# Attention kernel: folded position weights, one fetch per tile, and the row maximum as the bias of ScalarE's exponential

**Profile.** One profiled execution on the slowest core, in us unless ns is written; L12 is line 12 of the kernel. 1 busy time (PEld: TensorE's weight loads), 2 busy tenths in 40 slices (PEclk: granted clock), 3 DMA queues, 4 the chain that ended last, 5 costly groups with the idle time before them and its releaser, 6 DMA issues.

```text
span 389.4 us, 7472 instructions
## 1 busy us (share of the span) xinstructions
PE 350.3 (90%) x2626; PEld 284.2 (73%) x2626; DVE 293.3 (75%) x877; ACT 211.9 (54%) x381; POOL 120.7 (31%) x93
## 2 busy tenths in 40 slices
PE   8799989598998999979697799999989899999995
PEld 7465878476767788757376477888869687998895
DVE  1778658679675889889978989899977897655433
ACT  2372444235524464465946569786785358674431
POOL 0322000025344384617475345745102400103000
PEclk9999999999999999999779999999999999999998
DMA  7900099999996299369900000000000000000000
GB/s 261 348 23 1 14 364 197 195 325 289 165 243 271 83 170 257 117 255 197 135 1 3 0 0 3 3 0 2 1 29 2 1 0 29 2 2 28 3 0 27
DMA packets 53618, 39.33 MB, mean 101 GB/s; under 512 B 36295, under 2 KB 46927, under 8 KB 53326
## 3 DMA queue, kind: packets, MB, share of 16 engines
q1 hardware_dynamic: 51940, 36.66, 40.0%
q10 hardware_dynamic: 1642, 2.21, 1.7%
HBM read 21.10 MB, written 17.73 MB: 100 GB/s over the span
## 4 chain that ended last, share of the span: by engine, by line
PE 51%; DVE 23%; DMA 9%; SPq 8%; issue 3%; ACT 2%; POOL 1%; DVEq 0%; ACTq 0%
PE ps L1336 12%; PE ps L1209 7%; PE ps L1142 4%; DMA vo_scratch<-RS 3%; SPq L445 3%; DMA outV<-in_wffn 3%; PE ps L1319 3%; PE ps L1320 3%; PE ps L1321 3%; DVE x L1010 3%; DVE sm L860 2%; SPq L399 2%; PE ps L1193 2%; DVE RF L745 2%; PE ps L1170 2%
## 5 line engine op out<-in xcount | busy, mean ns | idle before, releaser
L1336 PEld LDWEIGHTS ps<-RE 128*128 128x128 f32 x512 | 60.6, 192 | 5.2 <-ACT RE L710 1.7
L1336 PE MATMUL ps<-RE 128*128 128x128 f32 x512 | 62.3, 276 | 2.0 <-DVE x L1010 2.0
L710 ACT ACTIVATE RE<-ps,RL 128x512 f32<-128x512 f32 x64 | 43.7, 687 | 33.8 <-PE ps L1321 33.1
L504 POOL TENSOR_TENSOR RS<-RS,mx 128x1232 f32<-128x1232 f32 x16 | 35.9, 2249 | 84.1 <-DVE mx L855 84.0
L1010 DVE SCALAR_TENSOR_TENSOR x<-ps,RL,x 128x128 f32<-128x128 f32 x128 | 35.9, 344 | 19.1 <-PE ps L1336 18.6
L508 POOL TENSOR_TENSOR RS<-RS,fac 128x1232 f32<-128x1232 f32 x16 | 36.0, 2252 | 34.4 <-DVE fac L865 34.2
L1209 PE MATMUL ps<-outV,RT 128*128 128x128 f32 (+1 forms) x320 | 39.0, 277 | 3.6 <-DVE x L949 1.3
L1209 PEld LDWEIGHTS ps<-outV,RT 128*128 128x128 f32 (+1 forms) x320 | 37.2, 192 | 5.6 <-issue 4.1
L1142 PE MATMUL ps<-hr,hqs 64*128 64x108 f32 x512 | 33.6, 278 | 2.5 <-DVE RZ L807 2.0
L818 DVE TENSOR_TENSOR RS<-ps,RS 128x512 f32<-128x512 f32 (+1 forms) x48 | 27.2, 582 | 10.9 <-ACT hw L600 6.4
L1142 PEld LDWEIGHTS ps<-hr,hqs 64*128 64x128 f32 x512 | 30.6, 187 | 5.2 <-ACT RZ L594 2.3
(11 more groups left out here) (164 smaller groups left out, 734.6 us busy)
## 6 DMA issues: line engine op xcount, KB each, us to landing
pos_scratch<-RZ SPq DMA_DIRECT2D x32, 432.0 KB, 5.0
RS<-pos_scratch SPq DMA_DIRECT2D x64, 154.0 KB, 5.6
vo_scratch<-RS SPq DMA_DIRECT2D x4, 616.0 KB
outV<-vo_scratch SPq DMA_DIRECT2D x4, 576.0 KB, 5.5
RE<-in_ew SPq DMA_DIRECT2D x2, 1024.0 KB, 6.3
x<-in_x SPq DMA_DIRECT2D x4, 256.0 KB, 9.8
out<-x SPq DMA_DIRECT2D x4, 256.0 KB, 2.2
outV<-in_wffn SPq DMA_DIRECT2D x1, 768.0 KB, 12.4
```

Of the source, the lines that this page charges most:

```text
L504: nc.gpsimd.tensor_tensor(s_heads(t), s_heads(t), wide(mx, t), ALU.subtract).then_inc(sm_sub, 1)
L710: nc.scalar.activation(ehT[:, j % EHR, :], ps[:, e1_bank(g, k), :], ACT.Silu, bias=eb1[:, k:k + 1]).then_inc(eh_done, 1)
L1336: last = nc.tensor.matmul(ps[:, e2_bank(g, e), D * k:D * k + D], ehT[:, (2 * j + i) % EHR, P * k:P * k + P], ew2[:, 2 * e + i, :], start=( ...
```

**Timings so far.**

| | before |
|---|---|
| median of 3 runs | 394.01 us (391.11 to 395.56) |
| the profiled execution | 391.17 us, span 389.4 us |
| TensorE busy | 350.3 us (90%) |
| VectorE busy | 293.3 us (75%) |
| ScalarE busy | 211.9 us (54%) |
| GpSimd busy | 120.7 us (31%) |

**Computes.**

```python
head_r = (_pos_emb(rpos) @ Wr).reshape(-1, D_V, N_HEADS)
hq = (q @ Wq).reshape(Bq, Lq, D_K, N_HEADS)
hk = (k @ Wk).reshape(Bq, Lk, D_K, N_HEADS)
hv = (v @ Wv).reshape(Bq, Lk, D_V, N_HEADS)
attn = jnp.einsum('bidn,bjdn->bijn', hq, hk)
idx = Lq - 1 - jnp.arange(Lq)[:, None] + jnp.arange(Lk)[None, :]
b_full = jnp.einsum('bidn,jdn->bijn', hq, head_r)
attn = attn + jnp.take_along_axis(b_full, idx[None, :, :, None], axis=2)
attn = attn + jnp.einsum('bjdn,d->bjn', hk, ub_w)[:, None, :, :]
attn = attn + jnp.einsum('jdn,d->jn', head_r, vb_w)[idx][None]
attn = jnp.where(attn_mask[..., None], -INF, attn / jnp.sqrt(128))
attn = jax.nn.softmax(attn, axis=2)
out = jnp.einsum('bijn,bjdn->bidn', attn, hv) * jax.nn.sigmoid(q @ head_w)[:, :, None, :]
out = layernorm(out.reshape(Bq, Lq, -1) @ Wo + q)
x = x + out
# then: x += bit-linear FFN; x += gelu cross product with ctx; x += mixture of 8 experts (top 2)
```

**Patch.**

1. Folded weights. The per-head queries and their three-pass product with Wq are gone. Instead `a` makes the position heads, `h` multiplies them with Wq transposed into a table `G` (once for all groups), and `r` multiplies the normalised tokens with `G`, over 128 rows, two matmuls a unit in place of eight pairs by head. The two bias vectors enter through the last channel, which is free because the normalised tokens sum to zero; the extra rows of the mask matmul and their twelve small transfers go away.
2. Scores lie pairwise by head (`k j h`), so that one fetch of 616-byte runs brings a whole tile: 16 fetches in place of 64. The values' rows in DRAM are paired too.
3. GpSimd no longer subtracts over 128x1232; it multiplies the 128x16 maxima by -SCALE. ScalarE does 16 exponentials of 77 columns a tile, each with its head's maximum as bias.
4. All four engine orders are new; the prologue's jobs use 2 banks in place of 6.

```diff
 def mx_step(t):                                   # GpSimd
     pool.wait_ge(sm_max, t + 1)
-    nc.gpsimd.tensor_tensor(s_heads(t), s_heads(t), wide(mx, t), ALU.subtract).then_inc(sm_sub, 1)
+    if t >= SR:
+        pool.wait_ge(sm_exp, EX * (t - SR + 1))
+    nc.gpsimd.tensor_scalar(low[:, t % SR, :], mx[:, t % SR, :], -SCALE, None, ALU.mult).then_inc(sm_sub, 1)
...
-def ex_step(t):                                   # ScalarE
+def ex_step(n):
+    t, i = n
     act.wait_ge(sm_sub, t + 1)
-    nc.scalar.activation(s_tile(t), s_tile(t), ACT.Exp, scale=SCALE).then_inc(sm_exp, 1)
+    for m in range(NH // EX * i, NH // EX * (i + 1)):
+        row = s_heads(t)[:, m // 2, m % 2, :]
+        last = nc.scalar.activation(row, row, ACT.Exp, bias=low[:, t % SR, m:m + 1], scale=SCALE)
+    last.then_inc(sm_exp, 1)
...
 def h_step(n):                                    # TensorE
...
-        nc.tensor.matmul(bank, wqh[:, cols], q_hi_, start=True, stop=False)
-        nc.tensor.matmul(bank, wqh[:, cols], q_lo_, start=False, stop=False)
-        last = nc.tensor.matmul(bank, wql[:, cols], q_hi_, start=False, stop=True)
+    for i in range(2):
+        last = nc.tensor.matmul(ps[:, pair_bank(("h", n), i), 0:RHALF], wqT[halfrows(i), k, :], hr[halfrows(i), ring_of[source], k % 2, :],
+                                start=True, stop=True)
...
 def r_step(n):                                    # TensorE
...
-    for m in range(UH // 2):
-        for i in range(2):
-            rows = slice(DK * i, DK * i + DK)
-            last = nc.tensor.matmul(ps[:, pair_bank(("r", n), i), WIN * m:WIN * m + WIN], hqs[rows, u % 2, m, s, :],
-                                    hr[rows, 4 * u + m, w0:w0 + WIN], start=True, stop=True)
+    for i in range(2):
+        k0 = UH // 2 * u + UH // 4 * i
+        last = nc.tensor.matmul(ps[:, pair_bank(("r", n), i), 0:UH // 2 * WIN], qTf[:, NBLK * (g % 2) + s, :],
+                                G[:, k0:k0 + UH // 4, w0:w0 + WIN, :], start=True, stop=True)
...
 def ri_step(n):                                   # SyncE
-    g, s = n
+    g, b = n
...
-        for b in range(B):
-            skewed = bass.AP(block.tensor, block.offset + b * BLK * UNITS * UROW + BLK - 1, [[UNITS * UROW - 1, BLK], [WIN, NH], [1, J]])
-            sp.dma_start(s_heads(GT * g + b)[BLK * s:BLK * s + BLK], skewed).then_inc(in_pos[g], 16)
+    skewed = bass.AP(posd.tensor, posd.offset + t * BASE + 2 + 2 * (BLK - 1), [[STEP, P], [2 * WIN, PAIRS], [1, 2 * J]])
+    sp.dma_start(view(s_tile(t), 2 * J), skewed).then_inc(in_pos[t % RING], 16)
```

More of the change, by code:

```diff
@@ L42 @@
 UROW = UH * WIN
+STEP = 1792
+BASE = P * STEP + 2048
 SLOTS = 4
@@ L45 @@
 LAG = 2
-SEL = 3 * B
-MROWS = J + SEL
+EX = 2
 SCALE = float(D) ** -0.5
@@ new lines @@
+r0.1.0 h0.0 h0.1 j17 j18 r0.0.1 j19 a0.2 h0.2 j20 j21 r0.1.1 h0.3 j22 j23 a0.3 kw0 q0 r0.0.2 j25 j27 h0.4 ub0 j29 h0.5 qn2 r0.1.2 h0.6 j31 h0.7 r0.0.3
+q1 r0.1.3 qs3 r1.0.0 r1.1.0 qw0 v0.0 r1.0.1 r1.1.1 v0.1 c0 v1.0 mx0 v1.1 c1 v2.0 c2 r1.0.2 v2.1 mx1 r1.1.2 v3.0 nm0 v3.1 mx2 r1.0.3 c3 r1.1.3 nm1
+r2.0.0 r2.1.0 r2.0.1 q2 qn3 r2.1.1 mx3 nm2 pv0 c4 mx4 c5 mx5 pv1 r2.0.2 c6 r2.1.2 mx6 pv2 nm3 c7 r2.0.3 r2.1.3 nm4 q3 mx7 nm5 r3.0.0 pv3 nm6 ya0 c8
+nm7 mx8 c9 r3.1.0 yn0 pv4 r3.0.1 fs0 mx9 pv5 fq0 r3.1.1 nm8 r3.0.2 pv6 r3.1.2 nm9 fg0 pv7 fg1 r3.0.3 fg2 r3.1.3 fg3 pv8 c10 fd0 mx10 c11 fd1 mx11 fd2
@@ new lines @@
+c12 fd3 gs0 nm10 gn0 pv9 c13 ya1 mx12 mx13 nm11 c14 go0 rs0 mx14 rn0 yn1 c15 nm12 pv10 fs1 mx15 rl0 fq1 rw0 pv11 nm13 fg4 fg5 pv12 fg6 rb0 n0.0 fg7
+fd4 n0.1 fd5 fd6 fd7 gs1 n0.2 ya2 gn1 nm14 pv13 n0.3 yn2 nm15 go1 rs1 fs2 rn1 pv14 n0.4 fq2 n0.5 rl1 fg8 rw1 n0.6 pv15 fg9 rb1 fg10 n0.7 fg11 fd8 n1.0
+fd9 fd10 n1.1 fd11 gs2 ya3 gn2 n1.2 yn3 n1.3 go2 rs2 fs3 n1.4 rn2 n1.5 fq3 n1.6 rl2 n1.7 rw2 fg12 fg13 fg14 rb2 n2.0 fg15 fd12 fd13 fd14 fd15 gs3 n2.1
+gn3 n2.2 n2.3 go3 rs3 n2.4 rn3 n2.5 n2.6 rl3 rw3 n2.7 rb3 n3.0 n3.1 n3.2 n3.3 n3.4 n3.5 n3.6 n3.7
@@ new lines @@
+c14 go0 pu10 pv10 pt11 rn0 c15 pu11 rh0 m0.0 m0.1 rl0 m0.2 pt12 m0.3 pv11 m0.4 pu12 fq1 m0.5 fg4 pv12 rw0 fg5 n0.0 pt13 fg6 m0.6 ft4 rb0 fg7 m0.7 ft5
+fd4 m0.8 n0.1 ft6 fd5 m0.9 ft7 fd6 pu13 fd7 n0.2 m0.10 pv13 n0.3 gn1 gh1 pt14 n0.4 go1 pu14 m0.11 pv14 m0.12 pt15 m0.13 pu15 rn1 n0.5 m0.14 rh1 m0.15
+rl1 fq2 m1.0 fg8 n0.6 m1.1 fg9 pv15 rw1 m1.2 rb1 fg10 ft8 m1.3 n0.7 fg11 ft9 m1.4 fd8 n1.0 m1.5 ft10 fd9 n1.1 fd10 ft11 m1.6 fd11 m1.7 n1.2 m1.8 gn2
+m1.9 gh2 n1.3 m1.10 go2 n1.4 m1.11 m1.12 n1.5 rn2 m1.13 rh2 m1.14 n1.6 m1.15 rl2 fq3 n1.7 fg12 m2.0 m2.1 m2.2 fg13 n2.0 rw2 fg14 m2.3 m2.4 rb2 m2.5
@@ L148, in build @@
         keyl = sb("keyl", [P, B * NJG], F32R)
-        mov = sb("mov", [MROWS, NJG], BF16)
-        stat = sb("stat", [MROWS, T, P], BF16)
+        mov = sb("mov", [J, NJG], BF16)
+        stat = sb("stat", [J, T, P], BF16)
         ctxT = sb("ctxT", [P, BJ])
@@ L170, in build @@
         mx = sb("mx", [P, SR, NH])
+        low = sb("low", [P, SR, NH])
         sm = sb("sm", [P, SR, NH])
@@ L183, in build @@
         hdq = sb("hdq", [P, T])
-        with nc.sbuf_tensor("wqh", [P, NH * DK], F32R) as wqh, nc.sbuf_tensor("wql", [P, NH * DK], F32R) as wql:
-            pass
[L187 to L192, removed]
+        xq = sb("xq", [P, GT, D], BF16)
+        RF = sb("RF", [P, 3 * 1024])
+        with nc.sbuf_tensor("G", [P, NH * RPOS], F32) as G_, nc.sbuf_tensor("RZ", [P, SLOTS * UROW + 3 * GT * P], F32) as RZ:
+            pass
+        RL = sb("RL", [P, 4160])
         ew1_hi = sb("ew1_hi", [P, E * HID], F32R)
@@ L212, in build @@
         at[0] = 0
-        wr, wqT, wq = cut(RS, 1024), view(cut(RS, 1024), D), cut(RS, 1024)
-        table = cut(RS, RPOS)
+        wqU = view(cut(RS, 1024), D)
+        wr, wqT = RF[:, 0:1024], view(RF[:, 1024:2048], D)
         at[0] = RING // 2 * NJ
         vo = cut(RS, 2 * NH * D).rearrange("p (b n m) -> p b n m", b=2, m=D)
+        at[0] = RING // 2 * NJ
+        hkT = view(cut(RS, PAIRS * BJ), BJ)
+        hr = cut(RS, 4 * RHALF).rearrange("p (s i c) -> p s i c", s=2, i=2)
+        at[0] = RING // 2 * NJ + 2 * NH * D
+        table = cut(RS, RPOS)
         hvT = view(RT[:, 0:PAIRS * BJ], BJ)
         wo = view(RF[:, 2048:3072], D)
-        at[0] = 0
-        hkT = view(cut(RZ, PAIRS * BJ), BJ)
         at[0] = SLOTS * UROW
+        qTf = view(cut(RZ, 2 * GT * P), P)
+        at[0] = SLOTS * UROW + GT * P
         wv = cut(RZ, 1024)
-        urem = view(cut(RZ, 2 * BJ), BJ)
-        uparts = view(cut(RZ, 3 * BJ // 2).bitcast(BF16), BJ)
         at[0] = 0
@@ L232, in build @@
         headw = cut(outV, NH)
+        headl = cut(outV, NH)
+        ub = cut(outV, 1)
         at[0] = 0
@@ L273, in build @@
         in_x = [sem(f"in_x{g}") for g in range(GROUPS)]
-        in_q, in_ctx, in_wv, in_wk, in_wq, in_wqT, in_wo, in_ffn, in_small, in_const, in_mask, in_late, in_experts = (
-            sem(f"in_{n}") for n in ("q", "ctx", "wv", "wk", "wq", "wqT", "wo", "ffn", "small", "const", "mask", "late", "experts"))
+        in_q, in_ctx, in_wv, in_wk, in_wqT, in_wo, in_ffn, in_small, in_const, in_mask, in_late, in_experts = (
+            sem(f"in_{n}") for n in ("q", "ctx", "wv", "wk", "wqT", "wo", "ffn", "small", "const", "mask", "late", "experts"))
         pe_job, act_job, dve_job = sem("pe_job"), sem("act_job"), sem("dve_job")
-        const_done, wpart_done, mask_done, identb_done, quant_done, u_done, u_rows, ln0_done = (
-            sem(n) for n in ("const_done", "wpart_done", "mask_done", "identb_done", "quant_done", "u_done", "u_rows", "ln0_done"))
+        const_done, wpart_done, mask_done, identb_done, quant_done, wu_done, wv_done, ln0_done = (
+            sem(n) for n in ("const_done", "wpart_done", "mask_done", "identb_done", "quant_done", "wu_done", "wv_done", "ln0_done"))
         nm_done = sem("nm_done")
@@ L281, in build @@
         key_hi, key_lo = sem("key_hi"), sem("key_lo")
-        wq_hi, wq_lo = sem("wq_hi"), sem("wq_lo")
+        head_done = sem("head_done")
         q_done, q_hi = sem("q_done"), sem("q_hi")
-        pos_done, pos_even, pos_odd = sem("pos_done"), sem("pos_even"), sem("pos_odd")
+        pos_first, pos_done, pos_even, pos_odd = sem("pos_first"), sem("pos_done"), sem("pos_even"), sem("pos_odd")
         pos_out = [sem(f"pos_out{k}") for k in range(SLOTS)]
-        in_pos = [sem(f"in_pos{g}") for g in range(GROUPS)]
+        in_pos = [sem(f"in_pos{k}") for k in range(RING)]
         c_done, c_evac, hw_done = sem("c_done"), sem("c_evac"), sem("hw_done")
@@ L315, in build @@
         turn = {u: k for k, u in enumerate(turns)}
-        JOB_HR, JOB_HK, JOB_A, JOB_HV, JOBS = 0, 16, 24, 40, 48
-        JBANKS = 6
+        JOB_HK, JOB_A, JOB_HV, JOBS = 0, 8, 24, 32
+        JBANKS = 2
         both = lambda j: JOB_A <= j < JOB_HV
@@ L331, in job_out @@
         def job_out(j):
[L333 to L336 removed]
+            bank = ps[:, 4 + j % JBANKS, :]
             if j < JOB_A:
@@ L343, in key_out, with s_pairs, by_head, a_out @@
             n = j - JOB_A
```

(206 more changed lines are left out.)

145 lines of the change are left out of this document (54 added, 91 removed).

**Estimate beforehand.** The prediction took the kernel to be near TensorE's limit, busy 350 of 389 us. From 394 us it took 15 for TensorE and 3 for the start, added 5 for ScalarE: 381, predicted as 380 us, 364 to 396.

**Outcome.** New time over old: 1.150, so slower.

The changed kernel takes 452.85 us (median of 4 runs, 450.43 to 454.81) where the kernel before took 394.78 us in 4 runs on the same chip (391.11 to 397.75). The ratio is 1.150, 95% interval 1.140 to 1.161: 58 us slower.

A forecast was written before the change was run, and what follows sets the result against it.

The forecast's parts named there:

- the start and the transfers: At the start, fewer transfers in SyncE's queue: first softmax tile 5 to 15 us earlier, counted as 3 us gained.
- TensorE's net saving of 15 us: On TensorE, 39 us of query product and 4 of bias job go, 12 and 16 us come: 15 us less.
- the 96 query passes of 512 columns: On TensorE, the three-pass query product goes: 13.7 us for the first pass, about 12.6 for each other, 39 us.
- the position product: On TensorE, it loses its row pairing: from 33.6 us to 128 passes of 432 columns, about 50 us.
- the new table: On TensorE, the table replacing the query product: 64 matmul passes of 64 rows by 294 columns, about 12 us.
- the bias job of 4 us: On TensorE, the bias job goes, 4 us less.
- The cost of the short exponentials: On ScalarE, 0.25 us each, 4.0 us a tile, 45 us more in all; fits idle time, delayed evacuations cost 5 us.
- the strongest way to the slow side: Short exponentials take 0.45 us each, ScalarE gets 95 us more and limits the softmax stage: 400 us; slower given 0.13.

**Why the prediction was wrong.**

380 us was forecast, 364 to 396, and 452.85 measured.

**The main cause was never in the sum: the store of position scores got about a quarter of the DMA engines that it had before.** The change rewrote the address pattern of its DRAM side from 128 even rows to 4 steps of 32 rows. Packets of 3456 bytes kept their duration (0.136 us), but 3.5 were in flight in place of 11.3, so one store spread over 4.4 us in place of 1.1. VectorE and ScalarE waited 31.5 and 29.0 us for staging slots, VectorE another 31.7 us for the fetches behind the stores, and TensorE waited for both engines. With each store issued as four of 32 rows, and nothing else changed, the kernel took 390.57 us (this is "the store mended" below): 62 us less than the changed kernel, more than the whole loss. The same four-step pattern alone, put into the kernel before, made it take 482.69 us (one run). The Trainium skill, "DMA: Bandwidth & Descriptors", section "Rules for kernel authors", has the rule for it: "Put a dim whose size is a multiple of 16 (ideally the 128 partitions) outermost". By that rule the traces agree: DMA share 0.26 while hardly anything but stores ran.

The harm reaches past the stores. The last part of the values' fetch, 40 KB, kept SyncE 3.1 to 10.4 us with its issue in the changed kernel, four times, and 0.7 to 2.2 us with the store mended; stores and fetches that come after it in the queue start that much later.

**The step that failed** was the one on the start and the transfers: it counted how many transfers leave SyncE's queue and what each costs to issue, took that as a gain of 3 us, and did not ask how the new access pattern would be served. The changed line of the store had the answer. With the store mended, the first maximum of a softmax tile comes at 74.4 us where it came at 83.3 before, within the 5 to 15 us forecast; in the changed kernel it comes at 87.8.

**The clock made it worse.** In the 21 us from 119 us TensorE was busy 8.88 us and the granted clock was 0.58, a mix of its two levels, 1.2 and 2.4 GHz; with the store mended it was 20.47 us busy and the clock 1.00. The same 128 passes of the position product cost 59.8 us in the changed kernel and 52.3 with the store mended. How much of the 62 us is clock and how much is waiting was not separated.

**TensorE's net saving of 15 us was mis-sized, too.** The forecast took 39 us off for the 96 query passes of 512 columns that go, the sum of their busy times by line. But passes in a row overlap, and a mean of some 394 ns is not what one costs. TensorE's timeline of the kernel before:

```profile
66.21 0.40 PE L1129 MATMUL ps<-qTh,wql 128*128 128x512 f32 x1
66.45 0.39 PE L1127 MATMUL ps<-qTh,wqh 128*128 128x512 f32 x1
66.68 0.40 PE L1128 MATMUL ps<-qTl,wqh 128*128 128x512 f32 x1
66.91 0.39 PE L1129 MATMUL ps<-qTh,wql 128*128 128x512 f32 x1
```

They start 0.234 us apart, so 96 of them hold TensorE for 22.5 us, not 39. The other terms came about as forecast: the position product grew from 33.6 us to 52.3 (forecast 50), the new table took 11.7 (forecast 12), the bias job of 4 us went. So the removal paid some 16 us less than counted, and the whole saving is gone: the same sum with 22.5 comes to some 4 us more work, and TensorE's busy time is 350.3 us before and 353.7 with the store mended. That would be enough to cover the 10 us between the forecast and the mended kernel's 390.57, but the parts of those 10 us were not separated, and the mended kernel is not a perfect stand-in, as it issues 128 stores in place of 32 and its packets take 0.20 us.

**The cost of the short exponentials was about right, its effect was not.** The forecast was 4.0 us a tile for 16 instructions of 77 columns. Measured: 359 ns for one, but eight in a row take 2.15 us, 4.3 us a tile:

```profile
93.67 2.15 ACT L622 ACTIVATE RS<-RS,low 128x77 f32<-128x77 f32 x8
```

The Trainium skill, "ScalarE: Activation LUTs", section "What ACT_TABLE_LOAD costs", gives 280 ns + 0.833 ns a column for an instruction with a pointer as bias, an estimate of 344 ns for 77 columns, and an overlap of 93 ns in a row; by that figure the trace agrees (359 ns, 269 apart). The forecast added 5 us for them, and named as the strongest way to the slow side that they would become the limit. Neither happened. With the store mended, going back to the whole-tile exponential and GpSimd's whole-tile subtraction made the kernel 8.2 us slower (398.78 us; the engines' orders stayed as made for the short ones), and ScalarE had the room: it is busy 66% of the span with the short ones. The slow side did come, but from something else.

Shorter work in each tile's chain does not explain the 8.2 us. GpSimd's 2.25 us leave it, but ScalarE's 4.3 us replace 1.2, and from the end of a tile's maximum to the start of its sum the median is 15.0 us with the short exponentials and 15.4 without; only three of the last four tiles differ much, by 4.6 to 7.0 us. What differs is VectorE's busy time, 290.1 us against 301.3. With the whole-tile subtraction, 12 of its instructions ran over 0.4 us longer than their like and ended within 0.2 us after a GpSimd instruction that had started before them, 15.1 us too long together; with the short exponentials there were 5, 5.6 us too long together. The granted clock from 200 to 240 us was 0.74 against 0.93. How the 8.2 us divide between these was not separated.

**What to carry to other kernels.**

When a change touches an address pattern, read the slowest dimension of both sides before counting bytes, packets or issues: the same 128 rows written as 4 x 32 had 3.5 packets in flight in place of 11.3 here, and undoing that gave back 62 us. Work out the cost of removed matmuls from the distance of their starts in the timeline, not from their busy time by line. And an engine with room may take three times the work (ScalarE's exponentials, 19.6 us to 67.7) where that relieves a fuller one: look at where it idles, and at whom its work disturbed in its old place.

**What the runs showed of the hardware that was not expected.**

- A store of 128 rows of 3456 bytes with an outer dimension of 4 spread over 4.2 to 4.5 us where little else was under way; as one run of 128 rows it spread over 1.1 us. Four stores of 32 rows spread over 1.9 us: 11 packets in flight, but each took 0.20 us in place of 0.135; why was not tried.
- Some VectorE instructions last until GpSimd has finished. The 128x128 normalisation into `RL` took a mean of 459 ns with the whole-tile subtraction in place and 402 ns without it, the store being mended in both. First without, then with:

```profile
L765 DVE TENSOR_SCALAR RL<-x,mv,rstd 128x128 f32<-128x128 f32 x32 | 10.9, 402 | 3.0 <-POOL rstd L488 3.0
```

```profile
L761 DVE TENSOR_SCALAR RL<-x,mv,rstd 128x128 f32<-128x128 f32 x32 | 12.7, 459 | 3.0 <-POOL rstd L488 3.0
```

  The mean hides what happens: the median is 342 ns without and 340 with. One of the 32 took 2.28 us without, two took 2.20 and 2.27 us with, each while a GpSimd instruction of 2.25 us ran that had started 0.1 us before it, and each ended 0.08 us after that one. One of them, in the run with the subtraction (start, duration, work), GpSimd, then VectorE:

```profile
213.22 2.25 POOL L505 TENSOR_TENSOR RS<-RS,mx 128x1232 f32<-128x1232 f32 x1
213.35 2.20 DVE L761 TENSOR_SCALAR RL<-x,mv,rstd 128x128 f32<-128x128 f32 x1 [0.22 <-POOL rstd L488]
```

- Passes of 512 columns that are each recorded at some 394 ns start 0.234 us apart, at a granted clock of 1.00.
